# The input x of an attention kernel laid out with the eight tiles of a partition side by side in memory

## The chip, the cores and the metric

The kernel runs on all 8 cores of one Trainium2 chip, one program with different inputs on each core. The metric is the device time in microseconds (us) of the slowest core. Each of 3 executions gave one such time; their median is what is compared.

## The reference

A layer norm, then latent attention and a quantized linear layer side by side, both added to the input:

```python
xn = _layernorm(x, axis=-1)                       # x: (2, 1024, 256) f32
x = x + _L0_attn_ref(xn, Wq, Wkv_down, Wk_up, Wv_up) + _L0_ffn_ref(xn, weight)

# attention, 16 heads of 16
q = x @ Wq;  c_kv = x @ Wkv_down;  k = c_kv @ Wk_up;  v = c_kv @ Wv_up
q_rope, k_rope = _apply_rope(...)                 # 12 of the 16 dimensions rotated
scores = einsum(qf, kf) * scale, causal;  out = softmax(scores) @ v

# feed-forward: blocks of 128 quantized to fp8 and back
out = quant_dequant(x) @ quant_dequant(weight).T
```

## The kernel before

A core takes one of the two batch entries and four of the sixteen heads (64 of the 256 output columns). So each core needs all 1024 rows of its batch entry, 1 MB in float32, from its own copy of x in memory. The rows are eight tiles of 128 (one row per SBUF partition, 256 floats = 1 KB each), and two tiles make a chunk (`CT = 2`, four chunks).

How x lies in memory before: `kernel()` reorders it on the host into an array of 4 x 128 rows of 512 floats. Row `p` of chunk `c` holds row `p` of both tiles of that chunk, 2 KB, and the next partition's 2 KB follow at once. A chunk is one contiguous block of 256 KB.

How it is loaded: `X_LOADS` (L67) names five loads as (first tile, tiles): `[(0, 1), (1, 1), (2, 2), (4, 2), (6, 2)]`. They are called loads 0 to 4 here. Loads 0 and 1 fetch one tile each (128 pieces of 1 KB, every other KB of chunk 0's block). Loads 2, 3 and 4 fetch a whole chunk (128 pieces of 2 KB, the whole block). SyncE issues the five in that order (L565), then the rotation table (L566) and the feed-forward weight (L567); ScalarE issues the other weights (L689) at the same time as load 0. Each load has a semaphore of its own.

Who waits for x: VectorE computes the statistics of the layer norm of each tile, 

```python
dve.wait_ge(x_loaded[load_of(i)], 16)
nc.vector.bn_stats(stats[:, i, :], xs[:, i, :]).then_inc(stats_ready, 1)   # L854
```

and TensorE transposes the tiles (step `xt`, L1071). The order of each engine is written out by hand in a list of steps. VectorE's begins

```
set stats.0 stats.1 aggr.0 aggr.1 center stats.3 stats.2 amax.0 stats.5 stats.7 square.0 aggr.2 power cube.0
aggr.3 rstd.0 fit stats.6 scales.0 stats.4 aggr.6 aggr.7 aggr.4 aggr.5 prod.0 ...
```

where the number is the tile for `stats` and `aggr` (L858), and the chunk for the rest; `center` is L832, `amax` L481. So `stats.3` and `stats.2` need load 2, `stats.5` load 3, `stats.7` load 4, and the last two of the eight, `stats.6` and `stats.4`, need loads already waited for. Behind them come the projections' products (`prod`, L896) and then the attention itself, in stages of score matmuls, VectorE's maxima over them (L938), ScalarE's exponentials (L799) and the matmuls with v (L1194).

Of the kernel before, what the change touches and what calls it, by code (L numbers as in the profile page):

```python
# [13 lines left out]
P = 128  # L14
CORES = 8
BATCH, SEQ, EMBED = 2, 1024, 256
# [14 lines left out]
TILES = SEQ // P  # L31
CT = 2
CW = CT * P
CHUNKS = SEQ // CW
# [145 lines left out]
def build(nc, x, wqkv, wffn, table, out):  # L180
# [45 lines left out]
    with ExitStack() as ctx:  # L226
# [292 lines left out]
        def store(eng, s):  # L519
            eng.wait_ge(out_ready[s], 1)  # L520
            eng.dma_start(out.rearrange("(t p) n -> p t n", p=P)[:, stage_slice(s), :], out_sb[:, stage_slice(s), :])\
                .then_inc(out_stored, 16)
# [38 lines left out]
        @block.sync  # L561
        def _(sp):
            for k, (i0, n) in enumerate(X_LOADS):
                rows = x[i0 // CT * P:(i0 // CT + 1) * P, i0 % CT * EMBED:(i0 % CT + n) * EMBED]
                sp.dma_start(xs[:, i0:i0 + n, :].rearrange("p t e -> p (t e)"), rows).then_inc(x_loaded[k], 16)  # L565
            sp.dma_start(table_sb[:, :, :], table).then_inc(table_loaded, 16)  # L566
            sp.dma_start(w_sb[:, 0, :], wffn).then_inc(wf_loaded, 16)  # L567
            for s in out_order:
                store(sp, s)
            sp.wait_ge(out_stored, 16 * len(STAGES))  # L570
# [117 lines left out]
        def _(act):  # L688
# [9 lines left out]
            for e in act_steps:  # L698
# [88 lines left out]
                elif e[0] == "shift":  # L787
                    evict_shift(act, nc.scalar.copy, e).then_inc(act_drained, 1)
                elif e[0] == "t":
                    _, s, q = e  # L790
                    w = quad_width(s, q)
                    k = pv_at["pv", s, q]
                    if exp_at[e] == 0:
                        act.wait_ge(exp_scale_ready, 1)
                    bank_full(act, (*e, PAIR_HEADS - 1))
                    if k >= PR:
                        act.wait_ge(pv_done, k - PR + 1)
                    low, high = pair(e)
                    nc.scalar.activation(probs[:, k % PR, :, 0:w].rearrange("p (g b) n -> p b g n", b=PAIR_HEADS),  # L799
                                         ps[:, low:high + 1:high - low, 0:PAIR_HEADS * w]  # L800
                                         .rearrange("p b (g n) -> p b g n", g=PAIR_HEADS),
                                         ACT.Exp, scale=exp_scale[:, 0:1]).then_inc(act_drained, 1)
                elif e[0] == "oev":
                    evict_sums(act, nc.scalar.copy, e)
                elif e[0] == "unit":
                    bank_full(act, e)
                    nc.scalar.copy(unit_rows[:, :, :].rearrange("p a n -> p (a n)"), words(e, EH * COLS))\
                        .then_inc(act_drained, 1)
                elif e[0] == "wt":
                    bank_full(act, e)  # L810
                    nc.scalar.copy(wt[:, :].bitcast(F32), words(e, EH * COLS // 2)).then_inc(act_drained, 1)
                elif e[0] == "store":
                    store(act, e[1])
                elif e[0] == "xdt":
                    evict_dequantized(act, nc.scalar.copy, e).then_inc(act_drained, 1)
# [200 lines left out]
        def _(pe):  # L1016
            early_waited = False
            zeros_waited = False
            for at_step, e in enumerate(pe_steps):
# [109 lines left out]
                elif e[0] == "shift":  # L1129
# [10 lines left out]
                    ins.then_inc(s_filled, 1)  # L1140
                elif e[0] == "t":
                    _, s, q = e
                    j, blocks, i, n = quads(s)[q]
                    banks_free(pe, [(*e, b) for b in range(PAIR_HEADS)], ("shift", s), ("turn", j // CT))
# [21 lines left out]
                    for g in range(PAIR_HEADS):  # L1166
                        for k in range(blocks):
                            k0 = (j + k) % CT * P
                            at = (g * blocks + k) * n * P
                            for b in range(PAIR_HEADS):  # L1170
# [5 lines left out]
                                if g == PAIR_HEADS - 1 and k == blocks - 1:  # L1176
                                    ins.then_inc(t_filled, 1)
                elif e[0] == "pv":
                    _, s, q = e
                    j, blocks, i, n = quads(s)[q]  # L1180
                    k = pv_at[e]
# [102 lines left out]
```

## Time and profile before

| | us |
|---|---|
| median of 3 executions | 56.54 (56.5 to 56.75) |
| profiled execution, its own time | 56.77 |
| span of its slowest core (core 1) | 55.0 |
| spans of the 8 cores | 54.1 to 55.0 |

| engine, core 1 | busy us | share of the span |
|---|---|---|
| PE (TensorE) | 48.2 | 88% |
| DVE (VectorE) | 45.7 | 83% |
| ACT (ScalarE) | 39.7 | 72% |
| POOL (GpSimd) | 37.2 | 68% |

The span is the time from the first to the last instruction of a core; the execution's own time is 1.77 us more, which lies around it. The page also cuts the span into 40 slices of 1.375 us and gives for each what the core's DMA engines moved:

```profile
DVE  3447039999999999999999999999999998499540
DMA  0599781000000000000000000000000000020042
GB/s 0 163 325 39 162 292 56 0 0 0 0 6 6 12 0 0 0 6 0 0 12 0 0 0 0 0 0 12 0 0 0 0 0 12 0 48 0 12 95 48
```

The first row is VectorE's busy share in tenths, the second that of the 16 DMA engines, the third the rate in GB/s. The inputs are in after the seventh slice.

### The profile page before, as it was taken

How to read it: one execution, taken by the hardware profiler on the slowest of the kernel's cores; microseconds unless marked ns; L12 is line 12 of the kernel's file. 1: busy time of each engine (PE TensorE's matmuls, PEld its weight loads, DVE VectorE, ACT ScalarE, POOL GpSimd, SP SyncE). 2: the span in 40 equal slices, each digit the busy share in tenths (PEclk: the TensorE clock that was granted, in tenths of full speed). 3: DMA queues.
4: the chain of work that ended last, by engine and by line, in shares of the span. 5: the costliest groups of instructions: out<-in, count | busy, mean ns of one | idle time of the engine just before them, and what ended most of it. 6: DMA issues, size and time to landing. Idle time of an engine off the chain costs nothing.

```text
span 55.0 us, 1730 instructions; the slowest of 8 cores (54.1 to 55.0 us)
## 1 busy us (share of the span) xinstructions
PE 48.2 (88%) x636; PEld 31.9 (58%) x636; DVE 45.7 (83%) x148; ACT 39.7 (72%) x82; POOL 37.2 (68%) x89
## 2 busy tenths in 40 slices
PE   4999979999995978999996989898999998999800
PEld 2334649979963665866564537344456387869300
DVE  3447039999999999999999999999999998499540
ACT  1998664676545959499989547998997998998100
POOL 4789300115999999994999989899603939941820
PEclk9999999999999999999999999999999999999999
DMA  0599781000000000000000000000000000020042
GB/s 0 163 325 39 162 292 56 0 0 0 0 6 6 12 0 0 0 6 0 0 12 0 0 0 0 0 0 12 0 0 0 0 0 12 0 48 0 12 95 48
DMA packets 2264, 1.79 MB, mean 33 GB/s; under 512 B 1232, under 2 KB 1872, under 8 KB 2256
## 3 DMA queue, kind: packets, MB, share of 16 engines
q1 hardware_dynamic: 1152, 1.26, 10.6%
q10 hardware_dynamic: 1104, 0.43, 2.9%
q8 instruction: 5, 0.08, 0.5%
q14 instruction: 3, 0.02, 0.2%
HBM read 1.43 MB, written 0.26 MB: 31 GB/s over the span
## 4 chain that ended last, share of the span: by engine, by line
DVE 48%; PE 16%; DMA 11%; POOL 7%; issue 7%; ACT 5%; SPq 1%; DVEq 0%; ACTq 0%; POOLq 0%
DVE block_max L938 23%; DMA xs<-x 11%; PE ps L1194 5%; DVE amax L481 3%; DVE stats L854 3%; PE ps L1172 3%; POOL summed L651 3%; PE ps L1123 3%; POOL raised L474 2%; ACT probs L799 2%; DVE unit_scale L985 2%; POOL quantized L661 1%; SPq L565 1%; PE ps L1205 1%; DVE newton L867 1%
## 5 line engine op out<-in xcount | busy, mean ns | idle before, releaser
L938 DVE TENSOR_REDUCE block_max<-ps 128x2 f32<-128x512 f32 (+1 forms) x40 | 22.8, 627 | 0.0
L799 ACT ACTIVATE probs<-ps,exp_scale 128x1024 f32<-128x1024 f32 (+1 forms) x20 | 19.7, 1027 | 1.9 <-PE ps L1172 1.7
L1123 PE MATMUL ps<-qk 48*128 48x256 f16 (+1 forms) x80 | 10.8, 260 | 0.3 <-DVE block_max L938 0.2
L1194 PE MATMUL ps<-probs,v_sb 128*17 128x128 f32 (+1 forms) x216 | 9.8, 310 | 0.0
L1172 PE MATMUL ps<-qk 50*128 50x128 f16 (+1 forms) x108 | 8.8, 235 | 0.4 <-DVE qk L548 0.2
L651 POOL TENSOR_TENSOR summed<-scaled,raised 128x256 f32<-128x256 f32 (+1 forms) x9 | 6.1, 700 | 0.9 <-PE ps L1138 0.9
L854 DVE BATCH_NORM_STATS2 stats<-xs 128x6 f32<-128x256 f32 x8 | 3.2, 420 | 4.0 <-DMA xs<-x 3.9
L1194 PEld LDWEIGHTS ps<-probs,v_sb 128*17 128x17 f32 x216 | 5.0, 97 | 2.5 <-issue 1.1
L661 POOL TENSOR_TENSOR quantized<-summed,raised 128x256 bf16<-128x256 f32 (+1 forms) x9 | 6.1, 697 | 0.3
L1123 PEld LDWEIGHTS ps<-qk 48*128 48x128 f16 x80 | 4.7, 94 | 2.7 <-DVE block_max L938 1.2
L1172 PEld LDWEIGHTS ps<-qk 50*128 50x128 f16 x108 | 4.8, 94 | 2.3 <-ACT probs L799 1.2
L1079 PE MATMUL ps<-wfold,xt_sb 128*128 128x192 f32 x32 | 5.8, 329 | 0.2 <-ACT xt_sb L530 0.2
L1025 PE MATMUL ps<-const-bfloat16-1.0 128*128 128x512 bf16 x12 | 5.0, 598 | 0.8 <-PEq L1276 0.8
L641 POOL TENSOR_TENSOR scaled<-xc,qinv 128x256 f32<-128x256 f32 x6 | 3.6, 613 | 2.9 <-DVE qinv L990 2.9
L1079 PEld LDWEIGHTS ps<-wfold,xt_sb 128*128 128x128 f32 x32 | 5.1, 190 | 0.5 <-ACT xt_sb L530 0.5
L610 POOL TENSOR_TENSOR tabs<-table_sb,both_scales 128x112 f32<-128x112 f32 x4 | 1.4, 372 | 5.4 <-DVE both_scales L878 5.4
L1025 PEld LDWEIGHTS ps<-const-bfloat16-1.0 128*128 128x128 bf16 x12 | 1.6, 140 | 3.5 <-issue 3.5
L785 ACT ACTIVATE raised<-scaled 128x512 f32<-128x512 f32 (+1 forms) x5 | 2.8, 566 | 0.4 <-POOL scaled L641 0.4
L619 POOL TENSOR_SCALAR xc<-xs,moments 128x256 f32<-128x256 f32 x6 | 2.9, 488 | 0.0
L1109 PE MATMUL ps<-late_top,ident_swap 64*128 64x256 bf16 x8 | 2.2, 276 | 0.7 <-ACT qk L534 0.7
L1071 PE MATMUL ps<-ident,xs 128*128 128x128 f32 x16 | 2.5, 278 | 0.4 <-DMA xs<-x 0.4
L474 POOL TENSOR_SCALAR raised<-raised 128x512 f32<-128x512 f32 (+1 forms) x4 | 2.1, 535 | 1.0 <-ACT raised L785 1.0
(142 smaller groups left out, 106.3 us busy)
## 6 DMA issues: line engine op xcount, KB each, us to landing
xs<-x SPq DMA_DIRECT2D x3, 256.0 KB, 6.3
xs<-x SPq DMA_DIRECT2D x2, 128.0 KB, 2.7
weights<-wqkv ACTq DMA_DIRECT2D x1, 192.0 KB, 2.9
out<-out_sb ACTq DMA_DIRECT2D x3, 64.0 KB, 1.7
table_sb<-table SPq DMA_DIRECT2D x1, 112.0 KB, 6.3
w_sb<-wffn SPq DMA_DIRECT2D x1, 64.0 KB, 6.0
out<-out_sb ACTq DMA_DIRECT2D x1, 32.0 KB, 1.5
out<-out_sb SPq DMA_DIRECT2D x1, 32.0 KB, 1.6
```

The costliest lines, as they stand in the source:

```text
L474: tensor_scalar(big, big, MOST_RAISED, LEAST_RAISED, ALU.min, ALU.max).then_inc(raised_ready[c], 1)
L641: ins = nc.gpsimd.tensor_tensor(work_of(scaled, c)[:, part, :], src[:, part, :], each.unsqueeze(2).to_broadcast([P, part.stop - part.start ...
L651: ins = nc.gpsimd.tensor_tensor(work_of(summed, c)[:, part, :], work_of(scaled, c)[:, part, :], work_of(raised, c)[:, part, :], ALU.add)
L661: ins = nc.gpsimd.tensor_tensor(work_of(quantized, c)[:, part, :], work_of(summed, c)[:, part, :], work_of(raised, c)[:, part, :], ALU.sub ...
L799: nc.scalar.activation(probs[:, k % PR, :, 0:w].rearrange("p (g b) n -> p b g n", b=PAIR_HEADS), ps[:, low:high + 1:high - low, 0:PAIR_HEA ...
L854: nc.vector.bn_stats(stats[:, i, :], xs[:, i, :]).then_inc(stats_ready, 1)
L938: nc.vector.tensor_reduce(maxima, scores, axis=AX.X, op=ALU.max)\
L1025: nc.tensor.matmul(ps[:, O_BANK, :], warm_rows, warm_columns, start=True, stop=True)
L1079: ins = nc.tensor.matmul(projection(c)[:, t, :], xt_sb[:, c, a, t * P:(t + 1) * P], wfold[:, a, :], start=(a == 0), stop=(a == EH - 1))
L1123: ins = nc.tensor.matmul(words(half, PAIR_HEADS * w)[:, g * w:(g + 1) * w], qk[rows, i // CT, 1, g, q0:q0 + P], qk[rows, u, 0, g, 0:w], st ...
L1172: ins = nc.tensor.matmul(ps[:, banks[b], at:at + n * P], qk[rows, j // CT, 0, g, k0:k0 + P], qk[rows, i // CT, 1, g, q0:q0 + n * P], start ...
L1194: ins = nc.tensor.matmul(ps[32 * h:32 * h + VC, O_BANK, at:at + n * P], v_sb[:, j + m, h, :], probs[:, k % PR, h, m * n * P:(m + 1) * n * ...
```

## The change

The host lays x out as 128 rows of 2048 floats: row `p` holds row `p` of all eight tiles, 8 KB, so the whole megabyte is one block in which a tile is a column 1 KB wide. The five loads read the same tiles into the same places in SBUF, in the same order. Their pieces keep their sizes (1 KB in loads 0 and 1, 2 KB in loads 2 to 4), but a piece now begins 8 KB behind the one before it, where it was 2 KB, and each load's 128 pieces are spread over the whole 1 MB.

```diff
             for k, (i0, n) in enumerate(X_LOADS):
-                rows = x[i0 // CT * P:(i0 // CT + 1) * P, i0 % CT * EMBED:(i0 % CT + n) * EMBED]
+                rows = x[:, i0 * EMBED:(i0 + n) * EMBED]
                 sp.dma_start(xs[:, i0:i0 + n, :].rearrange("p t e -> p (t e)"), rows).then_inc(x_loaded[k], 16)
...
-            "x": np.ascontiguousarray(x[b][:, features].reshape(CHUNKS, CT, P, EMBED).transpose(0, 2, 1, 3)
-                                      .reshape(CHUNKS * P, CT * EMBED)),
+            "x": np.ascontiguousarray(x[b][:, features].reshape(TILES, P, EMBED).transpose(1, 0, 2)
+                                      .reshape(P, TILES * EMBED)),
```

No engine's instructions change, in number or in order.

## Rows read from the trace of the kernel before

**Rows 1.** Spans of four cores (first to last instruction) and granted clock:
```profile
core 0: 54.3 us, clock 1.000
core 1: 55.0 us, clock 1.000
core 5: 54.1 us, clock 0.991
core 7: 54.6 us, clock 0.989
```

**Rows 2.** VectorE in time, core 1: start us, us, instruction [idle before it, releaser]:
```profile
3.43 0.98 DVE L854 BATCH_NORM_STATS2 stats<-xs 128x6 f32<-128x256 f32 x2 [1.31 <-DMA xs<-x]
4.54 0.67 DVE L832 TENSOR_SCALAR centered_sb<-weights,row_mean 128x256 f32<-128x256 f32 x1
7.76 0.75 DVE L854 BATCH_NORM_STATS2 stats<-xs 128x6 f32<-128x256 f32 x2 [2.55 <-DMA xs<-x]
8.43 0.67 DVE L481 TENSOR_REDUCE amax<-xc 128x4 f32<-128x512 f32 x1
9.02 0.74 DVE L854 BATCH_NORM_STATS2 stats<-xs 128x6 f32<-128x256 f32 x2
...
10.60 0.42 DVE L854 BATCH_NORM_STATS2 stats<-xs 128x6 f32<-128x256 f32 x1
```

**Rows 3.** The last of the eight statistics on cores 0, 5 and 7:
```profile
9.94 0.42 DVE L854 BATCH_NORM_STATS2 stats<-xs 128x6 f32<-128x256 f32 x1
...
9.73 0.42 DVE L854 BATCH_NORM_STATS2 stats<-xs 128x6 f32<-128x256 f32 x1
...
10.25 0.42 DVE L854 BATCH_NORM_STATS2 stats<-xs 128x6 f32<-128x256 f32 x1
```

**Rows 4.** VectorE on core 7: tiles 3 and 2, then tile 5, then tile 7:
```profile
5.79 0.74 DVE L854 BATCH_NORM_STATS2 stats<-xs 128x6 f32<-128x256 f32 x2
...
7.79 0.43 DVE L854 BATCH_NORM_STATS2 stats<-xs 128x6 f32<-128x256 f32 x1 [0.39 <-DMA xs<-x]
8.98 0.43 DVE L854 BATCH_NORM_STATS2 stats<-xs 128x6 f32<-128x256 f32 x1 [0.76 <-DMA xs<-x]
```

**Rows 5.** Stretches of core 1: us, engines' busy time, clock, DMA share, GB/s:
```profile
2.00:3.00 1.00, 1.00 (x4) 0.43 (x3) 0.12 (x1) 0.99 (x4) 0.82 (x5) 1.00 0.97 314
3.00:4.00 1.00, 1.00 (x4) 0.31 (x3) 0.45 (x2) 0.87 (x5) 0.89 (x6) 1.00 0.96 312
4.00:6.50 2.50, 2.50 (x12) 1.16 (x10) 1.21 (x4) 1.85 (x10) 2.01 (x9) 1.00 1.01 96
6.50:7.00 0.50, 0.50 (x4) 0.50 (x4) 0.00 (x0) 0.43 (x2) 0.00 (x0) 1.00 0.83 238
7.00:8.00 1.00, 0.60 (x5) 0.31 (x4) 0.24 (x1) 0.79 (x2) 0.00 (x0) 1.00 0.92 310
```

**Rows 6.** The stretch 4.0 to 6.5 us on cores 3 and 6, the extremes of eight:
```profile
4.00:6.50 2.50, 2.50 (x13) 1.43 (x12) 1.74 (x7) 1.99 (x9) 2.01 (x9) 1.00 0.90 154
...
4.00:6.50 2.50, 2.50 (x10) 1.15 (x9) 1.21 (x4) 1.87 (x10) 2.01 (x9) 1.00 0.91 95
```

**Rows 7.** The page on the DMA packets:
```profile
DMA packets 2264, 1.79 MB, mean 33 GB/s; under 512 B 1232, under 2 KB 1872, under 8 KB 2256
```

**Rows 8.** SyncE's issues, and issues to landing by line (KB each, median us):
```profile
0.74 2.26 SPq L565 DMA_DIRECT2D xs<-x  x5
...
xs<-x SPq DMA_DIRECT2D x3, 256.0 KB, 6.3
xs<-x SPq DMA_DIRECT2D x2, 128.0 KB, 2.7
```

## The prediction, written before the run

> **What bounds the kernel now.** I read the spans of all cores first, then VectorE in order of time, then the rates of the DMA engines by stretch, because the change touches nothing but the loads of x.
>
> The spans of the cores differ by 0.9 us [rows 1], though all run the same instructions at nearly the same clock. VectorE's rows tell where the difference arises. On core 1 the last of the eight statistics starts at 10.60 us of a span of 55.0: 44.4 us lie behind it [rows 1, 2]. On cores 0, 5 and 7 it starts at 9.94, 9.73 and 10.25 in spans of 54.3, 54.1 and 54.6, and again 44.4, 44.4 and 44.35 us lie behind it [rows 1, 3]. So all that follows the statistics takes the same time on every core, and whatever the loads delay them by is paid one for one at the end.
>
> Two landings set the time of the statistics. VectorE on core 1 has nothing to do from 4.54 + 0.67 = 5.21 us until load 2 lands at 7.76, a wait of 2.55 us; from there to the last statistic's start it does not wait again, 10.60 - 7.76 = 2.84 us of its own work [rows 2]. That work contains tile 7's statistics, the second of the pair that begins at 9.02. On core 7 load 2 was early and load 4 is the late one: tile 7 starts at 8.98 after a wait of 0.76 us, and the last statistic 1.27 us later [rows 3, 4]. So the span is 44.4 + the later of (load 2 + 2.84) and (load 4 + 1.27).
>
> The loads themselves are not slow by their size. From 2 to 4 us core 1 takes in 314 and 312 GB/s, and from 7 to 8 us 310. Between 4.0 and 6.5 it is 96 GB/s at a DMA share of 1.01: the engines hold packets that don't finish [rows 5]. At 313 GB/s those 2.5 us would have taken in 0.78 MB; they took in 0.24, so 2.5 x (1 - 96/313) = 1.7 us are lost there. All eight cores show this stretch, with 95 to 154 GB/s [rows 6]. It is the largest thing in the loads' time, and it is what the change could move in either direction.
>
> **The change part by part.** What goes and comes in instructions: nothing. Five issues on SyncE stay five, 2.26 us together from 0.74 us on [rows 8], with the same destinations and semaphores, and nothing is queued differently behind them.
>
> The packets. If the memory's contiguity had made larger packets, the change would break them up. It did not: 1872 - 1232 = 640 packets lie between 512 B and 2 KB, which are 2 x 128 pieces of 1 KB of loads 0 and 1, 128 each of table, weights and feed-forward weight; and 2256 - 1872 = 384 lie from 2 KB up, which are 3 x 128, the 2 KB pieces of loads 2 to 4 [rows 7]. One packet per partition and load, before and after: 0 us.
>
> The rate of a piece by its distance from the next. Loads 0 and 1 are already spread: each reads every other KB of a 256 KB block. They run between 2 and 4 us, at 314 and 312 GB/s; the contiguous loads 3 and 4 with the table reach 310 from 7 to 8 us [rows 5]. So a doubled distance costs nothing visible; the change makes it 8 times the piece for loads 0 and 1 and 4 times for loads 2 to 4, which no row shows. Bounds: as good as now, 0; or half the rate for x alone. x is 1.05 MB, 1.05/0.313 = 3.35 us of loading at the full rate; at half the rate load 4 is 3.35 us later, and core 7's span 54.6 + 3.35 = 57.95, 2.95 us over 55.0. I take 0, the row that is nearest.
>
> The slow stretch. If it hangs on the time (eight cores read at once) and not on the addresses, it stays: 0 us. What speaks for the time: it lies between 4.0 and 6.5 us on every core, though the cores had taken in different amounts by then, and the last contiguous block shows nothing of it [rows 5, 6]. If it hangs on the addresses of the second and third block, the new layout changes it. Bounds: it goes whole, -1.7 us, then load 2 lands at 7.76 - 1.7 = 6.06 on core 1, still behind the 5.21 at which VectorE is free, so all of it counts; or it grows by as much again, +1.7. I take 0, with both ends kept.
>
> The Trainium skill ("HBM Reference", Latency) gives 0.2 us for an access on average and 2 us at high load. That agrees in kind with a share of 1.01 at 96 GB/s [rows 5], and by it the stretch is a matter of load and stays where it is.
>
> The sum: 0 + 0 + 0. The profiled execution would be 55.0 + 1.77 = 56.8 again, and the median 56.5, the 0.2 us between them being that execution's own distance from the median.
>
> **The rivals.**
>
> Slower: pieces 8 KB apart move more slowly, since at any moment all engines read the same 1 or 2 KB column out of every 8 KB, and the memory's parts are used unevenly. The place is the arrival of loads 2 and 4. Until load 2 is in, 0.52 MB of x must come, 1.68 us at the full rate; until load 4, 3.35 us. If a byte of x takes a quarter longer, load 2 is 0.42 us and load 4 0.84 us later: core 1 gives 55.0 + 0.42, core 7 54.6 + 0.84, both 55.4, and the time is 56.54 + 0.4 = 56.95. It decides from about a sixth longer per byte (1.68/6 = 0.28 us). Against it: the spread loads 0 and 1 lose nothing [rows 5]. For it: a load then uses an eighth or a quarter of the addresses it spans, and loads 0 and 1 still used half. It also takes the form of a longer slow stretch, half as long again being 0.85 us: 57.4.
> The Trainium skill ("DMA: Bandwidth & Descriptors", Latency and other measured facts) warns of power-of-two row pitches and advises contiguous tiles: 207 GB/s at a pitch of 512 KiB, 164 at 2 MiB. By that ratio, an estimate from the page, x would load 26% longer; but a pitch of 8 KB is far below its cases, and no row here shows one.
>
> Faster: the slow stretch comes from contiguous blocks, where the 16 engines step through neighbouring addresses together. For it: loads 0 and 1, the spread ones, run at the full rate, and the trouble begins with load 2, the first contiguous one [rows 5]. Against it: load 4 is contiguous too, and isn't slowed. Half of the stretch gone is 0.85 us: 56.54 - 0.85 = 55.7; the whole is 54.8.
>
> First load late: load 0 now touches the whole megabyte, and whatever a first touch costs falls on it. VectorE waits 1.31 us for it already, but has 2.55 us of slack behind it on core 1 [rows 2] and 0.39 + 0.76 = 1.15 us on core 7 [rows 4]. Load 0 a microsecond late thus costs nothing by itself: 56.5, inside the forecast.
>
> **How the numbers follow.** No effect: 0.40, own range 56.3 to 56.8, time 56.5. Slower pieces or a longer stretch: 0.31, 56.9 to 58.2. Stretch shortened: 0.29, 54.8 to 56.2. A run of this kernel can tell about 0.5%, 0.28 us, from no change. The range 55.5 to 57.5 takes in the middle of both other cases and leaves out some 0.1 on each side.
>
> **What would show it.** That nothing changed: the same rates from 2 to 4 us, a stretch near 100 to 150 GB/s from 4.0 to 6.5 on all cores, load 2 landing between 5.8 (core 7, where VectorE reaches tile 3 without a wait) and 7.8 (core 1) [rows 2, 4]. For the slower rival: less than 300 GB/s from 2 to 4 us and again from 7 to 8, at a share near 1. For the faster: over 200 GB/s in the stretch and VectorE's wait before tile 3 under 1.5 us on core 1. The 44.4 us behind the last statistic must stay in every case; if they don't, the premise is wrong.

## The result and the profile after

The changed kernel took 58.77 us in the median of 4 executions (57.74 to 60.86), the kernel before 56.64 (56.5 to 56.77, 4 executions). The ratio of the two, with the slow executions left out (those with one half of the chip slower at a lower clock, or over 1.5% above the fastest), is 1.0257, interval 1.0198 to 1.0316; since the low clock turns out to be part of what the change does, the medians are used beside it. The forecast was 56.5 us, with 55.5 to 57.5 as range: wrong. The change makes the kernel slower: its fastest execution lies 1.0 us above the slowest of the kernel before, its median 2.1 us above.

The profiled execution is the fastest of the four, 57.74 us, with every core at a clock of 0.989 or more. Its spans against [rows 1]:

```profile
core 0: 55.9 us, clock 1.000
core 1: 55.8 us, clock 1.000
core 5: 55.4 us, clock 1.000
core 7: 55.5 us, clock 1.000
```

These four moved by 0.8 to 1.6 us. VectorE on core 0 in time (start us, us, instruction, idle before it and releaser), the statistics of the tiles alone, answering [rows 2, 3]:

```profile
4.56 0.43 DVE L854 BATCH_NORM_STATS2 stats<-xs 128x6 f32<-128x256 f32 x1 [2.44 <-DMA xs<-x]
5.30 0.43 DVE L854 BATCH_NORM_STATS2 stats<-xs 128x6 f32<-128x256 f32 x1 [0.31 <-DMA xs<-x]
...
8.64 0.75 DVE L854 BATCH_NORM_STATS2 stats<-xs 128x6 f32<-128x256 f32 x2 [2.45 <-DMA xs<-x]
...
9.89 0.74 DVE L854 BATCH_NORM_STATS2 stats<-xs 128x6 f32<-128x256 f32 x2
...
11.48 0.42 DVE L854 BATCH_NORM_STATS2 stats<-xs 128x6 f32<-128x256 f32 x1
```

Load 2 is taken up at 8.64 us; the last statistic starts 2.84 us later, and 55.9 - 11.48 = 44.4 us follow. Both are the figures of the kernel before: on this core load 2 is late and nothing behind it has changed. On core 1 another load is the late one:

```profile
4.36 0.43 DVE L854 BATCH_NORM_STATS2 stats<-xs 128x6 f32<-128x256 f32 x1 [2.24 <-DMA xs<-x]
7.10 0.43 DVE L854 BATCH_NORM_STATS2 stats<-xs 128x6 f32<-128x256 f32 x1 [2.31 <-DMA xs<-x]
...
7.90 0.74 DVE L854 BATCH_NORM_STATS2 stats<-xs 128x6 f32<-128x256 f32 x2
8.83 0.69 DVE L481 TENSOR_REDUCE amax<-xc 128x4 f32<-128x512 f32 x1 [0.19 <-POOL xc L619]
```

Here tile 1 (load 1) is waited for until 7.10 us, and load 2 is already in when VectorE gets to it. Behind the landing of load 1 lie 55.8 - 7.10 = 48.7 us. On core 7 the same sum gives 55.5 - 6.78 = 48.7. That is a third landing that can set the end, beside the two of the prediction (load 2 + 47.25, load 4 + 45.7).

The rates on core 1, against [rows 5] (us, busy time and count of PE, PEld, DVE, ACT and POOL, then PE's granted clock, the DMA share, GB/s):

```profile
2.00:3.00 1.00, 1.00 (x4) 0.43 (x3) 0.12 (x1) 0.99 (x4) 0.82 (x5) 1.00 0.72 218
3.00:4.00 1.00, 1.00 (x4) 0.31 (x3) 0.00 (x0) 0.51 (x3) 0.89 (x6) 1.00 1.23 169
4.00:6.50 2.50, 1.89 (x7) 0.72 (x5) 0.43 (x1) 0.84 (x4) 1.06 (x7) 1.00 0.66 138
6.50:7.00 0.50, 0.00 (x0) 0.00 (x0) 0.00 (x0) 0.00 (x0) 0.00 (x0) 1.00 1.05 361
7.00:8.00 1.00, 0.80 (x4) 0.39 (x4) 0.90 (x5) 0.16 (x1) 0.14 (x1) 1.00 0.91 336
```

From 3 to 4 us it is 169 GB/s, where it was 312. From 6.5 us on it is 361 and 336, though those loads lie 8 KB apart as well. The mean of the eight cores' rows for 3 to 4 us fell from 322 to 194 GB/s; for 4.0 to 6.5 it is 119 against 123. On cores 0, 3, 5 and 6, where load 2 is the late one, the low rates last longer, and the high rate comes behind them. Core 0:

```profile
6.50:7.00 0.50, 0.50 (x4) 0.50 (x4) 0.00 (x0) 0.48 (x3) 0.50 (x2) 1.00 0.98 119
7.00:8.00 1.00, 0.31 (x2) 0.01 (x1) 0.00 (x0) 1.00 (x5) 0.00 (x0) 1.00 0.66 113
8.00:9.00 1.00, 0.34 (x3) 0.35 (x4) 0.36 (x2) 0.45 (x2) 0.00 (x0) 1.00 1.05 406
```

So the layout slows the first loads, up to load 2 on four of the cores, and the later ones not.

### The profile page after: what moved, and what is told of

It is laid out like the page before. It is cut to its first block, busy times and chain, and to the rows that moved or that the text cites. A ratio compares the mean times of both kernels' runs of the same rounds, so it can differ in the third digit from the quotient of the medians.

```text
span 55.9 us, 1730 instructions; the slowest of 8 cores (55.0 to 55.9 us)
## 1 busy us (share of the span) xinstructions
PE 48.1 (86%) x636; PEld 31.9 (57%) x636; DVE 45.4 (81%) x148; ACT 39.5 (71%) x82; POOL 37.3 (67%) x89
## 2 busy tenths in 40 slices
DMA packets 2264, 1.79 MB, mean 32 GB/s; under 512 B 1232, under 2 KB 1872, under 8 KB 2256
## 4 chain that ended last, share of the span: by engine, by line
DVE 47%; PE 16%; DMA 12%; POOL 7%; issue 7%; ACT 5%; SPq 1%; DVEq 0%; ACTq 0%; POOLq 0%
DVE block_max L938 23%; DMA xs<-x 12%; PE ps L1194 5%; DVE amax L481 3%; DVE stats L854 3%; PE ps L1172 3%; POOL summed L651 3%; PE ps L1123 3%; POOL raised L474 2%; ACT probs L799 2%; DVE unit_scale L985 1%; POOL quantized L661 1%; SPq L565 1%; PE ps L1205 1%; DVE newton L867 1%
## 5 line engine op out<-in xcount | busy, mean ns | idle before, releaser
L1071 PEld LDWEIGHTS ps<-ident,xs 128*128 128x128 f32 x16 | 1.9, 146 | 1.9 <-DMA xs<-x 1.6
L530 ACT COPY xt_sb<-ps 128x512 f32<-128x512 f32 x4 | 2.2, 580 | 0.9 <-PE ps L1071 0.9
```

The lines of the kernel that those rows point to most:

```text
L1071: ins = nc.tensor.transpose(ps[:, bank(e), (a * CT + t) * P:(a * CT + t + 1) * P], xs[:, c * CT + t, a * P:(a + 1) * P], ident[:, :])
```

## The experiments

Each experiment puts the loads' pieces where a table says: `X_PLACES[k]` is the first float of load `k` and the number of floats from one partition's piece to the next (256 floats are 1 KB). The host writes x to the same places. The ratios are to the kernel before, run again beside each experiment (its medians were 56.4 to 56.6 us); the rates are those of one profiled execution each. All lines below are edits of the kernel before with this common part (its lines shift the line numbers by 1 or 2):

```diff
+X_PLACES = [(0, 2048), (256, 2048), (512, 2048), (1024, 2048), (1536, 2048)]   # the changed layout
-                rows = x[i0 // CT * P:(i0 // CT + 1) * P, i0 % CT * EMBED:(i0 % CT + n) * EMBED]
+                base, pitch = X_PLACES[k]
+                rows = x[base:base + P * pitch].rearrange("(p w) -> p w", w=pitch)[:, 0:n * EMBED]
```

**Is it the spread or the power of two?**

```diff
+X_PLACES = [(0, 2304), (256, 2304), (512, 2304), (1024, 2304), (1536, 2304)]   # pitch 9 KB
```

> The changed layout with one KB of padding per partition: pieces begin 9 KB apart, not 8, and still lie all over the block (1.15 MB). Theory A (the spread itself costs: each early load goes to memory not yet used, all over a megabyte): as slow as the change, 57.7 to 58.8 us, 2 to 4 us at about 200 GB/s. Theory B (the power of two in the pitch makes the engines hit the same parts of memory): back near 56.6 us, 300 GB/s from 2 to 4 us. Theory C (the slow stretch is a matter of time alone and the layout only moved who waits): as slow as the change.

Measured: 56.42 us in the median of 10 (56.2 to 56.83), ratio 0.9985 (0.9949 to 1.0022). Theory B: the pieces are spread over even more memory and nothing is lost. On core 1 the stretches from 3 to 4 and from 4.0 to 6.5 us:

```profile
3.00:4.00 1.00, 1.00 (x5) 0.36 (x4) 0.31 (x1) 0.53 (x4) 0.89 (x6) 1.00 1.01 326
4.00:6.50 2.50, 2.50 (x16) 1.75 (x15) 1.75 (x8) 1.87 (x9) 2.00 (x9) 1.00 0.78 180
```

The mean over the cores from 4.0 to 6.5 us is 214 GB/s, against 123 in the kernel before. So the slow stretch, too, depends on where x lies. The median gains nothing from it: the rates on both sides are lower than before (134 against 223 GB/s from 2 to 3 us, 227 against 304 from 7 to 8), and on core 1 VectorE waits for loads 3 and 4 instead, until 8.50 us.

**How small may the pad be?**

```diff
+X_PLACES = [(c, 2112) for c in (0, 256, 512, 1024, 1536)]                      # pitch 8 KB + 256 B
```

> The changed layout with 256 B of padding per partition, pitch 8448 B. If the pitch need only miss the exact power of two (addresses choose their part of memory by 256 B or finer): as the 9 KB pitch, 56.3 to 56.6 us. If the parts are chosen more coarsely than 1 KB, 256 B aren't enough and it stays near the change, 57.7 to 58.8.

Measured: 56.6 us (56.32 to 57.22), ratio 1.0002 (0.9968 to 1.0035). 256 B per 8 KB are enough; the mean from 3 to 4 us is 324 GB/s again.

**And half the pitch?**

```diff
+X_PLACES = [(0, 1024), (256, 1024), (512, 1024), (131072, 1024), (131072 + 512, 1024)]
```

> Half the pitch: four tiles side by side, 4 KB apart, in two blocks of 512 KB. If the cost grows with the pitch (fewer of the address bits below the pitch vary): between before and the change, 56.6 to 57.6 us. If it is a threshold at 8 KB: as before, 56.4.

Measured: 56.73 us (56.16 to 57.49), ratio 1.0003 (0.9967 to 1.0038). 329 GB/s from 3 to 4 us, so the first loads are not slow in the profiled execution. But the ratio leaves out four of the ten executions, at 57.07 to 57.49 us, where none of the 25 of the kernel before beside them was above 56.97. In each of the four it is one core (0 or 4) that is late, at 55.3 to 55.7 us with a clock of 0.993 or more, so the clock is not their cause. All ten against all 25 give medians of 56.73 and 56.47. A small loss at 4 KB, in some executions, is thus not excluded; what is late in them is open, as no trace shows one of them.

**Which loads pay?** Loads 0 and 1 alone 8 KB apart, the others contiguous:

```diff
+X_PLACES = [(0, 2048), (256, 2048), (262144, 512), (327680, 512), (393216, 512)]
```

> Only loads 0 and 1 spread (1 KB pieces, 8 KB apart, over 1 MB), loads 2 to 4 each from their contiguous block. If the cost of the change lies in loads 0 and 1: load 1 lands 2 to 3 us later than before and the time is 57.7 to 58.8. If it lies in loads 2 to 4: near 56.6.

Measured: 59.34 us (57.99 to 60.84, 5 executions); the clock was low on some core in four of the five, and the fifth, 57.99 us, is near the changed kernel's 57.74. The first two loads are enough for the whole cost of the change. Its complements, loads 2 to 4 spread at 6 KB and at 8 KB with loads 0 and 1 as before:

```diff
+X_PLACES = [(0, 512), (256, 512), (65536, 1536), (65536 + 512, 1536), (65536 + 1024, 1536)]
```

> Loads 0 and 1 contiguous as in the kernel before (one block of 256 KB), loads 2 to 4 spread over 768 KB at a pitch of 6 KB. Theory A (spread costs in whatever is loaded early): loads 0 and 1 at the old rate, load 2 late by up to 1 us against the kernel before, time 56.6 to 57.4. If only the 1 KB pieces of loads 0 and 1 suffer from the spread: 56.6, same as before. Theory B: 6 KB is no power of two, so 56.6.

Measured: 56.26 us (55.98 to 56.37), ratio 0.9956 (0.9924 to 0.9988): a little faster than before. Load 2 was not late: VectorE took it up at 5.69 to 7.09 us, before at 5.79 to 7.76.

```diff
+X_PLACES = [(0, 512), (256, 512)] + [(65536 + c, 2048) for c in (512, 1024, 1536)]
```

> The complement of the run in which only loads 0 and 1 were spread: loads 0 and 1 share their contiguous 256 KB as before, loads 2 to 4 lie 8 KB apart in a block of their own (its first 2 KB of each 8 KB unused). If the 8 KB pitch hurts any load that comes early: load 2 late by about 1 us, 57 to 58 us. If it hurts only the 1 KB pieces (half the addresses of a 2 KB piece at once) or only the first loads: within 0.3 us of before.

Measured: 56.61 us (56.36 to 56.98), ratio 1.0027 (0.9997 to 1.0057). With 8 KB between pieces, loads 2 to 4 cost at most 0.3 us, though they are the first to touch their block, and the mean rate from 4.0 to 6.5 us, when load 2 runs, is 173 GB/s against 123 before. Memory that is touched for the first time in 8 KB steps is therefore not slow in itself. Two readings were left: the 1 KB pieces, or being first.

**Narrow pieces or first loads?** Tiles 0 and 1 in one load of 2 KB pieces, in the changed layout and in the contiguous one:

```diff
+X_LOADS = [(0, 2), (2, 2), (4, 2), (6, 2)]
+X_PLACES = [(0, 2048), (512, 2048), (1024, 2048), (1536, 2048)]
```

> The changed layout, pieces 8 KB apart, but loads 0 and 1 made one load of tiles 0 and 1: all pieces 2 KB. If the 8 KB pitch hurts because of the narrow 1 KB pieces: 2 to 4 us near 300 GB/s and no more than 0.4 us over its contiguous partner of this call. If it hurts whatever is loaded first: near 200 GB/s from 2 to 4 us and about 1 us over the partner.

```diff
+X_LOADS = [(0, 2), (2, 2), (4, 2), (6, 2)]
+X_PLACES = [(0, 512), (65536, 512), (131072, 512), (196608, 512)]
```

> The contiguous partner: four loads, one per chunk, each from its contiguous 256 KB. All theories: VectorE starts about 0.3 us later than in the kernel before, which is slack; 56.3 to 56.9 us, 300 GB/s from 3 to 4 us.

Measured: 60.92 us (60.68 to 61.45) against 56.22 (55.96 to 56.96). Whatever is loaded first is hurt, wide pieces more than narrow ones. Core 1 of the first:

```profile
2.00:3.00 1.00, 1.00 (x4) 0.43 (x3) 0.12 (x1) 0.99 (x4) 0.82 (x5) 1.00 0.95 144
3.00:4.00 1.00, 1.00 (x4) 0.30 (x3) 0.00 (x0) 0.50 (x3) 0.89 (x6) 1.00 0.78 76
```

and of the second:

```profile
2.00:3.00 1.00, 1.00 (x4) 0.43 (x3) 0.12 (x1) 0.99 (x4) 0.82 (x5) 1.00 0.78 150
3.00:4.00 1.00, 1.00 (x4) 0.31 (x3) 0.00 (x0) 0.51 (x3) 0.89 (x6) 1.00 1.09 365
```

From 3 to 4 us the rate differs by almost five times on this core, and by three times in the mean of the cores (110 against 350 GB/s), for pieces of the same size. My range for the loss, about 1 us, was far too small, because most of it is the clock (below): in the four executions the cores that kept a clock of 0.98 or more have spans up to 56.4 us, those that did not up to 59.7. The contiguous partner has the lowest ratio to before of the study, 0.993 (0.9887 to 0.9973). It has one load fewer and beats both kernels by a little.

**One more doubling.** Loads 0 and 1 at 16 KB, the rest contiguous:

```diff
+X_PLACES = [(0, 4096), (256, 4096), (524288, 512), (589824, 512), (655360, 512)]
```

> Loads 0 and 1 with their 1 KB pieces 16 KB apart over 2 MB, loads 2 to 4 contiguous: the run with 8 KB, one doubling further. If the parts of memory in use halve with each doubling of the pitch from 8 KB on: 2 to 4 us at about 100 to 150 GB/s, load 1 another 2 us later, 60 us or more. If the 8 KB bit is the only one that matters: the same as with 8 KB, 58 to 60.8 us.

Measured: 58.96 us (57.31 to 60.52), and 244 GB/s from 3 to 4 us in the mean of the cores, where 8 KB had 205. It is no worse than 8 KB. So "half the parts of memory with each doubling" is wrong too; what of an address picks the part isn't settled here.

**The other direction.** Loads 0 and 1 each from a block of its own:

```diff
+X_PLACES = [(0, 256), (32768, 256), (65536, 512), (131072, 512), (196608, 512)]
```

> The other direction: loads 0 and 1 each from a contiguous block of 128 KB of its own (before, they share 256 KB in alternate KB); loads 2 to 4 as before. Theory A (each load pays for the memory it is the first to use): load 0 touches half as much as before and load 1 must now pay too; between -0.5 and +0.5 us of before. Theories B and C: same as before, 56.6.

Measured: 56.26 us (55.97 to 56.72), ratio 0.9969 (0.9928 to 1.001). No change that can be told.

**Is the slow stretch a matter of time?** SyncE's loads held back in both layouts:

```diff
+            sp.wait_ge(pads_set, 1)          # ahead of the five loads
```

> The kernel before with SyncE's loads of x held back until GpSimd has set its constants, near 5 us instead of 0.74. Read for the loads' rates alone, since the end only moves by the delay. If the slow stretch comes at a fixed time (something else uses the memory between 4 and 6.5 us): the delayed loads, 5.5 to 10 us, run at 300 GB/s after 6.5. If it comes with the loads' own progress (about 0.6 MB in, when load 2 runs): a stretch near 100 to 150 GB/s about 2 to 4.5 us after the first piece, so near 8 to 10 us.

> The changed kernel with SyncE's loads held back until near 5 us, when ScalarE's weights are long in; read for the loads' rates alone. If the slowness of loads 0 and 1 needs the weights' load beside it: they take 0.7 us each, as in the kernel before delayed in the same way. If not: load 1 ends 3 us or more after load 0's first piece, as undelayed (1.8 to 5.7 us).

Measured: 61.73 us (one execution) and 63.22 (two), whose ends say little. In the kernel before, delayed, core 1:

```profile
6.00:7.00 1.00, 0.00 (x0) 0.00 (x0) 0.00 (x0) 0.00 (x0) 0.00 (x0) 1.00 0.49 135
7.00:8.00 1.00, 0.13 (x1) 0.16 (x2) 0.24 (x1) 0.00 (x0) 0.00 (x0) 1.00 0.92 152
8.00:9.00 1.00, 0.98 (x6) 0.43 (x5) 0.91 (x5) 0.00 (x0) 0.00 (x0) 1.00 1.72 191
9.00:10.00 1.00, 0.89 (x3) 0.79 (x3) 0.16 (x1) 0.94 (x5) 0.94 (x2) 0.57 0.25 70
10.00:11.00 1.00, 0.86 (x3) 0.35 (x2) 0.00 (x0) 1.00 (x5) 0.00 (x0) 0.50 0.85 310
```

The low rates moved with the loads: 70 GB/s from 9 to 10 us, where a disturbance at a fixed time would have been over at 6.5. Each core has its lowest rate at another time, so that the mean of the cores is 171, 179 and 208 GB/s from 7 to 10 us. The slowness belongs to the first microseconds of the loads, whenever they start. The changed kernel, delayed, is slow again from 6 to 9 us (means over the cores 149, 122 and 110 GB/s, the kernel before delayed 172, 171 and 179), long after ScalarE's weights were in. The weights' load beside x is not needed for the effect.

**Does a transfer ahead protect the first loads?** The table's load issued ahead of x, in both layouts:

```diff
+            sp.dma_start(table_sb[:, :, :], table).then_inc(table_loaded, 16)
             for k, (i0, n) in enumerate(X_LOADS):
...
-            sp.dma_start(table_sb[:, :, :], table).then_inc(table_loaded, 16)
```

> The changed kernel with SyncE's load of the table (112 KB, contiguous) issued ahead of the five loads of x. Theory D (it is the start that hurts: all engines begin in step on addresses 8 KB apart, and any transfer ahead lets them drift apart): loads 0 and 1 at 46 ns a KB, over 280 GB/s from 3 to 4 us, time 56.6 to 57.2. Theory E (memory first used in 8 KB steps is slow, whenever it comes): near 200 GB/s again and 58 to 59.5 us.

> Its partner, the kernel before with the table ahead of x: every load of x 0.3 to 0.4 us later. All theories: 56.6 to 57.0 us.

Measured: 57.6 us (57.5 to 57.72) and 57.09 (56.92 to 57.51). The gap between the layouts is 0.5 us, where late loads alone cost 1.1 without the table ahead (worked out below). It is not clear of noise: the ratios to before are 1.0187 (1.0147 to 1.0227) and 1.0108 (1.0033 to 1.0183). The clock stays up in all executions of both. The rate from 3 to 4 us is 301 GB/s in the mean against 336, but from 4.0 to 6.5 it is 113 against 177. By the rates, the table ahead protects in part. This lies between the two theories; that the engines begin in step and drift apart with time would fit, and no run here shows it directly.

**Faster by padding?** Four loads with a pad of 256 B:

```diff
+X_LOADS = [(0, 2), (2, 2), (4, 2), (6, 2)]
+X_PLACES = [(0, 2112), (512, 2112), (1024, 2112), (1536, 2112)]
```

> Four loads of a chunk each (2 KB pieces throughout), the eight tiles side by side with 256 B of padding per partition, pitch 8448 B. If the pad heals the first load with 2 KB pieces as it did with 1 KB: 56.0 to 56.6 us, against 60.9 without the pad. If four contiguous loads are better than padded ones: 0 to 0.3 us over the 56.2 of the four contiguous loads.

Measured: 56.64 us (56.45 to 56.89), ratio 1.0026 (1.0004 to 1.0048). The pad takes away 4.3 us of the 60.92, and the contiguous four loads remain better by 0.4, by medians taken at different times.

**The scatter: TensorE's clock.** The executions of the changed kernel differ by 3.1 us, those of the one before by 0.3. The slower ones have a core with a mean clock of 0.94 to 0.96. The run with loads 0 and 1 spread was profiled in such an execution:

```profile
core 3: 56.0 us, clock 1.000
...
core 6: 58.6 us, clock 0.942
```

TensorE on core 3 and then on core 6, in time (L1073 are the transposes of x, L1047 four matmuls on the weights):

```profile
5.85 0.61 PE L1073 MATMUL ps<-ident,xs 128*128 128x128 f32 x2
7.44 0.44 PE L1073 MATMUL ps<-ident,xs 128*128 128x128 f32 x2 [0.98 <-DMA xs<-x]
...
8.35 0.92 PE L1047 MATMUL ps<-weights,centered_sb 128*128 128x192 f32 x4
```

```profile
5.27 0.38 PE L1073 MATMUL ps<-ident,xs 128*128 128x128 f32 x2
7.35 0.44 PE L1073 MATMUL ps<-ident,xs 128*128 128x128 f32 x2 [1.70 <-DMA xs<-x]
...
8.26 1.65 PE L1047 MATMUL ps<-weights,centered_sb 128*128 128x192 f32 x4
```

Load 1 lands at nearly the same time on both, 7.44 and 7.35 us. But core 6 was through with its earlier work sooner, at 5.65 us against 6.46, and stood idle for 1.70 us, core 3 for 0.98. On core 6 the same four matmuls then take 1.65 us, not 0.92, and its granted clock is

```profile
8.00:9.00 1.00, 0.88 (x4) 0.74 (x3) 0.87 (x3) 0.90 (x5) 0.92 (x2) 0.53 0.58 203
9.00:10.00 1.00, 1.00 (x5) 0.91 (x5) 0.94 (x3) 1.00 (x5) 0.03 (x1) 0.50 0.24 78
10.00:12.00 2.00, 2.00 (x12) 2.00 (x11) 1.12 (x10) 1.26 (x4) 0.00 (x0) 0.50 0.00 0
12.00:14.00 2.00, 2.00 (x8) 2.00 (x7) 0.96 (x7) 1.62 (x5) 0.37 (x1) 0.50 0.00 0
14.00:16.00 2.00, 2.00 (x12) 1.91 (x12) 1.04 (x6) 0.62 (x2) 0.01 (x1) 0.78 0.00 0
```

half, 1.2 of 2.4 GHz, until past 14 us. The spans differ by 2.6 us. With load 1 late on both by the same amount, this is the price of the clock alone. Core 1 of the same execution was idle for 1.69 us and went the way of core 6. But the length of the idle time does not decide by itself. Core 5 waited longest, with load 1 as late, and its clock stayed up, its span at 56.0 us:

```profile
7.45 0.44 PE L1073 MATMUL ps<-ident,xs 128*128 128x128 f32 x2 [2.24 <-DMA xs<-x]
```

```profile
8.00:9.00 1.00, 0.89 (x6) 0.64 (x6) 0.71 (x4) 0.80 (x5) 0.82 (x2) 1.00 0.67 244
```

What sets core 5 apart from cores 1 and 6 is open. To test whether filling the idle time keeps the clock up, the changed kernel got four more of the matmuls that keep TensorE busy at the start:

```diff
-    warm.12 xt.0:1 bound:2 fold:0 xt.1:3 norm ...
+    warm.16 xt.0:1 bound:2 fold:0 xt.1:3 norm ...
```

> The changed kernel with 16 warming matmuls at the start, not 12: TensorE stays busy about 1.7 us longer, over most of the time in which it would wait for load 1. If the runs above 58 us come from TensorE standing idle and its granted clock falling to 0.50 after it: no core below 0.98 in any run, 57.2 to 57.8 us, little spread. If the low clock is a disturbance from outside: still some cores at 0.94 to 0.97 and times up to 60 us.

Measured: 57.6 us (57.49 to 57.8), ratio 1.0206 (1.0148 to 1.0263), no core below a clock of 0.988 in four executions. TensorE on core 1 is now busy with them until 7.27 us, and on no core does it wait 0.3 us or more for load 1:

```profile
3.72 3.55 PE L1027 MATMUL ps<-const-bfloat16-1.0 128*128 128x512 bf16 x9
7.11 0.60 PE L1073 MATMUL ps<-ident,xs 128*128 128x128 f32 x4
```

So the change costs 57.6 - 56.5 = 1.1 us by late loads in every execution, and up to 3.3 us more (60.86 - 57.6), 1.2 in the median, by a clock that falls on some core. On every core in the traces whose mean clock lies below 0.98, TensorE had stood idle for some 1.5 us or more, in one gap or two, before the clock fell. How sure the cure is, four executions can't tell: the low clock came in three of four without the added matmuls and in none of four with them, but also in none of the four with the table ahead, whose profiled execution has a gap of 1.64 us.

## Why the prediction was wrong, point by point

**The instructions and packets.** Right. The profile after has the same 2264 packets in the same classes of size, and the same instructions.

**The rate of a piece by its distance from the next.** This is the step that failed. I took 0, from loads 0 and 1 of before, whose pieces lie 2 KB apart, and carried it to 8 KB. The reading under it was weak too: the 314 and 312 GB/s are those of core 1, the highest of the eight from 2 to 3 us (mean 223), and ScalarE's 192 KB of weights, which land 2.9 us after their issue at 0.75, are in them. After the change, the rate from 3 to 4 us fell by 40% (322 to 194 GB/s in the mean), and the padded runs show that neither the distance nor the spread did it but the exact 8 KB (16 KB lowers it as well, to 244). The slower rival named the pitch, and priced it at 0.4 us, with a quarter longer per byte over all of x. The runs show another distribution: loads 0 to 2 carry all of it, and behind them the rate reaches 336 and 361 GB/s on core 1 and 406 on core 0. Its other form, a longer slow stretch, is what cores 0, 3, 5 and 6 show. In the place of its mechanism (the pitch uses the memory's parts unevenly, for every load alike) stands one that only bites at the start of the loads. What makes the start special is open: the cold memory, the weights' load and the width of the pieces are excluded by runs, the engines' being in step was only argued. Whether it takes all eight cores starting together is open as well, since every run here used all eight.

The Trainium skill's row on HBM row pitches at large powers of two ("DMA: Bandwidth & Descriptors", Latency and other measured facts) was the right rule, and I set it aside because the pitches that it measures, from 512 KiB on, are so much larger. The first loads of this case agree with it: 8 KB costs as well, 194 GB/s where it was 322. Its cure, at a pitch of 4 MiB, was 4 KiB of padding, and 192 B did not help; here, at 8 KB, 256 B did (ratio 1.0002).

**The slow stretch.** I took it to hang on the time and not on the addresses. Both halves of that are refuted: delayed loads take it along, and a pitch of 9 KB or 8 KB + 256 B raises the rate of these 2.5 us from 123 to 214 and 213 GB/s. That the changed layout left the mean of these 2.5 us where it was (119 against 123) fits the 0 in the sum by luck and not by the reason given, and on four cores the low rates last past 6.5 us. What had spoken for the time, that it lay in the same microseconds on all cores, only said that all cores start their loads at the same time.

**First load late.** "Costs nothing by itself" was worked out for load 0 alone. Load 0 was late by 0.9 us on core 1 (4.36 against 3.43) and indeed cost nothing. Load 1 was late by 3.1 us on core 1 (tile 1's statistics end at 7.10 + 0.43, where the first pair ended at 3.43 + 0.98 [rows 2]), and it has a chain of its own that I had not looked for: statistics of tile 1, then the mean-free copy on GpSimd and the block maxima, and TensorE's transposes. Behind its landing lie 48.5 to 48.7 us, 1.4 more than behind load 2's. With it, the span is, by this estimate, the latest of load 1 + 48.6, load 2 + 47.25 and load 4 + 45.7. On four of the eight cores after the change load 1 decides.

**44.4 us behind the last statistic.** Held on the four cores where load 2 decides (44.4 on core 0, 55.9 - 11.48). Where load 1 decides it is 0.2 to 0.4 us more, since the late transposes have become a part of the path.

**What was missing from the sum.** The clock. TensorE's warming matmuls end between 5.1 and 6.1 us in both kernels; while x came in time, TensorE waited for it 0.40 us at most. A late load there costs its own lateness and then, on some cores of some executions, up to 2.6 us more. The prediction looked at VectorE's slack alone and priced a late load at most at its lateness.

## What to carry to other kernels

A layout in which the pieces of the first load lie exactly 8 KB apart lowered the rate at which this kernel's inputs arrive by 40% with 1 KB pieces and to a third with 2 KB pieces, with the same bytes; padding each partition's row by 256 B, or making the first loads contiguous blocks, avoided it. Measure such a layout at the start of a kernel, where it hurt, and not behind other loads, where it cost 0.3 us at most. Ask of each late input which engine idles meanwhile: if it is TensorE right after its warm-up, a halved clock can follow that costs more than the wait. Four more filler matmuls kept the clock up in four of four executions.

## What the runs showed of the hardware

- Loads at a pitch of exactly 8 KB, started first: 194 GB/s from 3 to 4 us with 1 KB pieces, 110 with 2 KB pieces (means of 8 cores). The same pitch after 0.26 MB of contiguous x: ratio 1.0027, and 173 GB/s from 4.0 to 6.5 us, where contiguous loads had 123. At 16 KB 244, at 4 KB 329, at 8 KB + 256 B 324.
- On all 8 cores the contiguous chunks of the kernel before have a slow stretch of some 2.5 us soon after the loads start (95 to 154 GB/s). It moves with the loads when they are delayed, and with the layout: from 4.0 to 6.5 us a pitch of 9 KB has 166 to 275 GB/s.
- After 1.70 us of idle TensorE behind the warm-up and two transposes the granted clock was 0.50 from 8 to past 14 us; after 0.98 us and after 2.24 us on other cores of the same execution, and after 1.24 us on core 1 of the changed kernel, it stayed at 1.00.
